# Value products around the transpose of the maxima, unread products in the head, and reordered first and last groups of the second stage

### Which function is being tuned?

```python
q = LN(x) @ Wq.T + bq;  k = ctx @ Wk.T + bk;  v = ctx @ Wv.T + bv      # split into 16 heads
score = q @ k.T + where(mask == 0, -1e10, 0)
x = x + tanh(g_xattn) * softmax(score) @ v
def ternary_linear(z, w):
    w_t = sign(w) * (abs(w) > 0.5 * mean(abs(w)))
    return z / (rms(z) + 1e-8) @ w_t.T
x = x + tanh(g_ffn) * ternary_linear(gelu(ternary_linear(LN(x), w_up)), w_down)
```

### Which lines change?

- In each half-step four of the eight heads' value products are issued before the transpose of the maxima and four behind it.
- In the head TensorE also multiplies the identity by itself in its pauses, into a part of PSUM that nobody reads. The keys' buffer is cleared by ScalarE instead of GpSimd, three of the first four key copies are issued by ScalarE instead of two, the gates are loaded from ScalarE's queue, and VectorE copies the weights behind the first mixing matrix.
- Between the stages, the second stage's norms of groups 0 to 3, the transposes of group 2 and the low part of groups 0 to 2 are issued earlier, and the statistics of group 15 later.
- In the second stage GpSimd takes the root alone, and VectorE does the three steps of the scale behind it.
- In the last groups the sums of squares stand inside the down products; the last group's down products go to other banks and don't wait for the finish before.

The semaphores' declarations, and moves of lines in VectorE's head that are told above, are left out of the diff.

```diff
                                  mask_v[b, bass.ds(g * GP, GP), :].partition_broadcast(S)).then_inc(d_ld[parity], 16)
-                if isinstance(g, int) and g == 0:
-                    sp.dma_start(gates[:, 0:1], g_xattn.partition_broadcast(P)).then_inc(d_gate, 16)
-                    sp.dma_start(gates[:, 1:2], g_ffn.partition_broadcast(P)).then_inc(d_gate, 16)
 ...
                 sp.wait_ge(s_k32, g + 1)
-                for b in (range(2, UB) if isinstance(g, int) and g == 0 else range(UB)):
+                for b in (range(3, UB) if isinstance(g, int) and g == 0 else range(UB)):
 ...
             pool.memset(nmax_hl[:, :, :, :, :], 0.0).then_inc(s_hl0, 1)
-            pool.memset(km[0][:, :, :, :, :].bitcast(F32), 0.0).then_inc(s_zero[0], 1)
 ...
                     key_columns(g + 1, 1 - parity)
+                if isinstance(g, int) and g == GROUPS - 2:
+                    ffn_norm(0, 0)
+                    ffn_norm(1, 1)
+                if isinstance(g, int) and g == GROUPS - 1:
+                    ffn_norm(3, 1)
 ...
                 if isinstance(g, int) and g == GROUPS - 2:
-                    ffn_norm(0, 0)
-                    ffn_norm(1, 1)
-                if isinstance(g, int) and g == GROUPS - 1:
                     ffn_norm(2, 0)
-                    ffn_norm(3, 1)
             groups(pool, step, GROUPS, tail=4)
-            def ffn_scale(g, parity):
 ...
-                base = g * RMS_STEPS
+            def ffn_root(g):
 ...
                 pool.wait_ge(f_ms, g + 1)
+                need(pool, f_eps, g)
                 pool.tensor_tensor(rt[:, :], mean_sq[:, :], half_exp[:, 0:GP], ALU.pow).then_inc(f_rt, 1)
-                pool.wait_ge(f_rt, base + 1)
-                pool.tensor_tensor(rt_eps[:, :], rt[:, :], rms_eps[:, :], ALU.add).then_inc(f_rt, 1)
-                pool.wait_ge(f_rt, base + 2)
-                pool.tensor_tensor(rt_inv[:, :], rt_eps[:, :], minus_one_exp[:, :], ALU.pow).then_inc(f_rt, 1)
 ...
-                pool.wait_ge(f_rt, base + 3)
-                pool.tensor_tensor(rs[parity][:, :], rt_inv[:, :], tanh_g[:, 1:2].to_broadcast([P, GP]), ALU.mult).then_inc(f_rs, 1)
 ...
                 if exists(i - 2):
-                    ffn_scale(i - 2, parity)
+                    ffn_root(i - 2)
 ...
                     ffn_norm(i + 4, parity)
+                if isinstance(i, int) and i == 1:
+                    ffn_scalars(GROUPS - 1, 1)
             residual(GROUPS * 2 - 1, 1)
-            ffn_scalars(GROUPS - 1, 1)
 ...
             act.dma_start(w_in[:, 2, :], Wv).then_inc(d_w, 16)
+            act.dma_start(gates[:, 0:1], g_xattn.partition_broadcast(P)).then_inc(d_gate, 16)
+            act.dma_start(gates[:, 1:2], g_ffn.partition_broadcast(P)).then_inc(d_gate, 16)
 ...
                 act.copy(xh[parity][:, :], ps_m[:, 0:TOK]).then_inc(f_xh, 1)
+            act.wait_ge(s_const, CONSTANTS)
+            act.activation(km[0][:, :, :, :, :].rearrange("p b u a s -> p (b u a s)"),
+                           ones[:, 0:1].to_broadcast([P, UB * UP * HQ * S]), ACT.Copy, scale=0.0).then_inc(s_zero[0], 1)
 ...
             act.wait_ge(s_zero[0], 2)
-            for b in range(2):
+            for b in range(3):
 ...
                     gelu(i, parity)
-                if exists(i + 2):
+                if exists(i + 2) and not (isinstance(i, int) and i == 0):
 ...
                     squares(i, parity)
+            ffn_hi(2, 0)
 ...
         def _(dve):
+            dve.memset(ps_o[:, 0:P], 0.0).then_inc(s_ozero, 1)
 ...
             dve.memset(bv_b[:, :, D:VC], 1.0)
-            dve.wait_ge(s_wT_ps, 2)
-            dve.tensor_copy(b_c[:, :, :].rearrange("p i a -> p (i a)"), ps_o[:, 512:512 + 2 * HQ]).then_inc(s_bc, 1)
 ...
             dve.tensor_scalar(bv_b[:, :, 0:D], bv_in[:, :, :], tanh_g[:, 0:1], None, ALU.mult)
+            dve.wait_ge(s_wT_ps, 2)
+            dve.tensor_copy(b_c[:, :, :].rearrange("p i a -> p (i a)"), ps_o[:, 512:512 + 2 * HQ]).then_inc(s_bc, 1)
 ...
                     ternary_weights()
+                if isinstance(g, int) and g == GROUPS - 1:
+                    ffn_lo(1, 1)
 ...
                 normalise(u, 0, 0)
-                if isinstance(g, int) and g == GROUPS - 1:
-                    ffn_lo(1, 1)
 ...
                     ffn_variance(g - 1, 1 - parity)
+                if isinstance(g, int) and g == GROUPS - 2:
+                    ffn_lo(0, 0)
 ...
                     take_maxima(u + 2, 0)
-                if isinstance(g, int) and g == GROUPS - 2:
-                    ffn_lo(0, 0)
 ...
             groups(dve, step, GROUPS, tail=4)
+            ffn_lo(2, 0)
 ...
             def mean_square(g):
-                need(dve, f_rt, (g - 1) * RMS_STEPS + 1)
+                need(dve, f_rt, g)
 ...
                 dve.tensor_tensor(sq_sum[:, :], sq_pair[:, 0, :], sq_pair[:, 1, :], ALU.add).then_inc(f_sqs, 1)
+            def scale(g, parity):
 ...
+                dve.wait_ge(f_rt, g + 1)
+                dve.tensor_tensor(rt_eps[:, :], rt[:, :], rms_eps[:, :], ALU.add).then_inc(f_eps, 1)
+                dve.wait_ge(f_eps, g + 1)
+                dve.reciprocal(rt_inv[:, :], rt_eps[:, :]).then_inc(f_recip, 1)
+                dve.wait_ge(f_recip, g + 1)
+                dve.tensor_tensor(rs[parity][:, :], rt_inv[:, :], tanh_g[:, 1:2].to_broadcast([P, GP]), ALU.mult).then_inc(f_rs, 1)
 ...
                 final = isinstance(g, int) and g == GROUPS - 1
+                if isinstance(g, int) and g == GROUPS - 2:
+                    dve.wait_ge(f_down, g + 1)
 ...
                         dve.wait_ge(f_last, t // 2 + 1)
-                    got = ps_s[:, P * t:P * t + P] if final and t >= 2 else ps_o[:, TOK * parity + P * t:TOK * parity + P * t + P]
+                    got = (ps_t, ps_s)[t // 2][:, P * t:P * t + P] if final else ps_o[:, TOK * parity + P * t:TOK * parity + P * t + P]
 ...
             def ffn_step(i, parity):
-                if exists(i - 2):
+                if isinstance(i, int) and i == GROUPS:
+                    square_sum(i - 1)
+                if exists(i - 2) and not (isinstance(i, int) and i == GROUPS + 1):
                     mean_square(i - 2)
-                if exists(i - 1):
+                if exists(i - 1) and not (isinstance(i, int) and i == GROUPS):
 ...
                 if exists(i - 2):
+                    scale(i - 2, parity)
+                    if isinstance(i, int) and i == GROUPS:
+                        mean_square(i - 1)
                     finish(i - 2, parity)
-                if exists(i + 2):
+                if exists(i + 2) and not (isinstance(i, int) and i == 0):
 ...
-            ffn_stats(GROUPS - 1)
-            dve.wait_ge(f_bn, GROUPS)
-            ffn_variance(GROUPS - 1, 1)
+                if isinstance(i, int) and i == 1:
+                    ffn_stats(GROUPS - 1)
+                    dve.wait_ge(f_bn, GROUPS)
+                    ffn_variance(GROUPS - 1, 1)
 ...
         def _(pe):
-            def transpose_group(g, parity):
+            def keep_busy(count):
 ...
+                for _ in range(count):
+                    pe.matmul(ps_o[:, 0:P], ident[:, :], ident[:, :], start=True, stop=True)
 ...
+            def transpose_group(g, parity, fill=0):
 ...
                 last.then_inc(s_xT_ps, 1)
+                keep_busy(fill)
 ...
                 last.then_inc(s_st, 1)
-            def weighted_values(g, parity, unit, pair):
+            def weighted_values(g, parity, unit, pair, ns=range(8)):
 ...
                 need(pe, s_attn, e - 1)
-                for n in range(HP):
+                for n in ns:
 ...
                                          prob[:, pair * 2 + b, n, :], v_b[parity][:, at:at + VW], start=True, stop=True)
-                last.then_inc(s_pv_ps, 1)
+                if ns[-1] == HP - 1:
+                    last.then_inc(s_pv_ps, 1)
 ...
             pe.wait_ge(s_const, CONSTANTS)
+            pe.wait_ge(s_ozero, 1)
+            keep_busy(8)
 ...
             last.then_inc(s_maskT_ps, 1)
+            keep_busy(4)
+            transpose_group(0, 0, 4)
+            pe.wait_ge(s_wT, 2)
+            project(0, 0)
 ...
-            transpose_group(0, 0)
-            pe.wait_ge(s_wT, 2)
-            project(0, 0)
 ...
             project_v(0, 0, 1, 1)
+            keep_busy(7)
 ...
             pe.wait_ge(s_k32, 1)
-            transpose_group(1, 1)
+            transpose_group(1, 1, 7)
 ...
                     ffn_transpose(1, 1)
-                weighted_values(g, parity, 0, 0)
+                weighted_values(g, parity, 0, 0, range(HP // 2))
                 transpose_maxima(g * 2 + 1)
+                weighted_values(g, parity, 0, 0, range(HP // 2, HP))
 ...
                     ffn_transpose(0, 0)
-                weighted_values(g, parity, 1, 0)
+                weighted_values(g, parity, 1, 0, range(HP // 2))
 ...
                     transpose_maxima(g * 2 + 2)
+                weighted_values(g, parity, 1, 0, range(HP // 2, HP))
```

(39 more changed lines are left out.)

### What did one profiled run look like?

The page is one execution under the profiler, slowest core; times in us unless marked ns, Lnnn a source line. Parts: engine busy times, 40 slices in busy tenths (PEclk is TensorE's granted clock), DMA queues, the critical chain, the costliest instruction groups (busy, mean ns, idle before and its releaser), DMA issues. The chain is left out here.

```text
span 403.9 us, 16818 instructions
## 1 busy us (share of the span) xinstructions
PE 366.2 (91%) x6616; PEld 314.0 (78%) x6616; DVE 288.2 (71%) x876; ACT 217.0 (54%) x357; POOL 254.6 (63%) x353
## 2 busy tenths in 40 slices
PE   1866999999999999999999999478699999999996
PEld 1755888888888888888888888356489898989886
DVE  8956798897897898898898887625255656465553
ACT  1424665565566566566557557213665757575750
POOL 7627365865855855855856824340879878786554
PEclk9969999999999999999999999958789999999996
DMA  5633333232332332342242012000000101010112
GB/s 151 151 91 76 81 86 80 71 95 60 82 92 52 84 97 52 80 102 52 78 104 53 17 43 56 2 2 2 2 1 28 54 26 52 26 52 28 52 32 73
DMA packets 56501, 24.40 MB, mean 60 GB/s; under 512 B 28752, under 2 KB 54288, under 8 KB 56464
## 3 DMA queue, kind: packets, MB, share of 16 engines
q1 hardware_dynamic: 55408, 23.48, 23.0%
q10 hardware_dynamic: 1056, 0.39, 0.4%
HBM read 11.27 MB, written 4.19 MB: 38 GB/s over the span
## 5 line engine op out<-in xcount | busy, mean ns | idle before, releaser
L476 ACT ACTIVATE prob<-ps_q,exp_sb 128x512 f32<-128x512 f32 x128 | 92.5, 773 | 94.2 <-PE ps_q L919 84.8
L662 DVE TENSOR_REDUCE nmax<-ps_s 128x8 f32<-128x512 f32 x128 | 82.3, 685 | 10.7 <-PE ps_s L893 7.7
L931 PE MATMUL ps_o<-v_b,prob 128*64 128x54 f32 x2048 | 73.8, 226 | 0.6 <-ACT prob L476 0.6
L931 PEld LDWEIGHTS ps_o<-v_b,prob 128*64 128x64 f32 x2048 | 65.6, 139 | 10.5 <-issue 3.3
L348 POOL TENSOR_TENSOR X<-X,attn 128x256 f32 (+1 forms) x32 | 23.4, 732 | 64.5 <-DVE attn L686 64.2
L1071 PE MATMUL ps_o<-wdT,h 128*128 128x128 f32 x496 | 61.1, 282 | 1.0 <-DVE ctx_in L829 0.9
L1071 PEld LDWEIGHTS ps_o<-wdT,h 128*128 128x128 f32 x496 | 58.2, 196 | 1.6 <-issue 1.0
L893 PE MATMUL ps_s<-km,qm 128*128 128x256 f32 x256 | 51.7, 321 | 5.0 <-issue 3.2
L893 PEld LDWEIGHTS ps_s<-km,qm 128*128 128x128 f32 x256 | 36.5, 192 | 19.3 <-DVE v_b L653 7.9
L914 PE MATMUL ps_q<-qm,km 32*64 32x256 f32 x1024 | 44.2, 402 | 5.3 <-DVE xl L733 1.6
L829 DVE SCALAR_TENSOR_TENSOR ctx_in<-ps_o,rs,X 128x128 f32<-128x128 f32 x62 | 17.5, 344 | 32.5 <-POOL rs L424 32.5
(11 more groups left out here) (132 smaller groups left out, 712.0 us busy)
## 6 DMA issues: line engine op xcount, KB each, us to landing
X<-in_x SPq DMA_DIRECT2D x16, 256.0 KB, 2.8
ctx_in<-in_ctx SPq DMA_DIRECT2D x16, 256.0 KB, 3.2
qm<-q SPq DMA_DIRECT2D x64, 64.0 KB, 2.0
km<-k SPq DMA_DIRECT2D x62, 64.0 KB, 2.0
out<-ctx_in SPq DMA_DIRECT2D x15, 256.0 KB, 2.3
mask_rep<-in_mask_BxS_ik SPq DMA_DIRECT2D x32, 64.0 KB, 3.0
wu_in<-in_L_ffn_w_up SPq DMA_DIRECT2D x1, 256.0 KB, 5.3
wd_in<-in_L_ffn_w_down SPq DMA_DIRECT2D x1, 256.0 KB, 6.2
```

Of the source, the lines that this page charges most:

```text
L476: act.activation(prob[:, b].rearrange("p n s -> p (n s)"), ps_q[:, 512 * b:512 * b + 512], ACT.Exp, scale=cols[:, 0:1], bias=cols[:, 1:2]) ...
L662: dve.tensor_reduce(nmax[:, :, :, a], ps_s[:, 512 * (a % 2):512 * (a % 2) + 512].rearrange("p (h b s) -> p h b s", h=2, b=UB), AX.X, ALU.m ...
L931: last = pe.matmul(ps_o[64 * b:64 * b + 64, 512 * pair + 64 * n:512 * pair + 64 * n + VW], prob[:, pair * 2 + b, n, :], v_b[parity][:, at: ...
```

### What were the times without the change?

| What | Value |
|---|---|
| Median of three runs | 405.8 us (405.63 to 406.14) |
| The profiled execution | 405.69 us, its span 403.9 us |
| TensorE busy | 366.2 us, 91% of the span |
| VectorE busy | 288.2 us, 71% |
| GpSimd busy | 254.6 us, 63% |
| ScalarE busy | 217.0 us, 54% |
| Mean granted TensorE clock | 0.958 of full speed |

### Faster or slower?

Faster: a run takes 4.1% less time than it did.

The changed kernel takes 388.57 us (median of 4 runs, 387.81 to 391.03), against 405.85 us before: a ratio of 0.959, with a 95% interval of 0.9551 to 0.9629. The profiled execution took 391.03 us with a span of 389.2 us, so it is the slowest of the four; its mean granted clock was 0.977, where the other three had 0.984 to 0.986. The two profiles therefore differ by 14.7 us, and the medians by 17.3 us. Two more executions of it took 390.16 and 394.83 us; the second, over 1.5% above the fastest, counts as slow, and ratios are those of fast runs.

What follows compares the result with a forecast made beforehand. The prediction took TensorE to bound the kernel. Gains of 4.5 us in the loop, 4.5 us in the gap, 3 us at the end and 1.5 us in the head sum to 13.5 us, giving 392.3 us, range 387.5 to 398 us.

Steps and rivals of the forecast that it cites:

- the loop: Attention loop: the cast and VectorE's value addition start about 0.2 us sooner; 0.15 us in some 30 half-steps, 4.5 us.
- the gap between the stages: Between the stages: TensorE's wait before group 2's transposes nearly goes, the wait for xl is partly filled; 4.5 us.
- the end: Last groups: the last group no longer waits for the finish before, and its scale comes sooner; 3 us.
- the head: Kernel's start: unread products keep the clock up from 25 to 30 us, and VectorE's shorter setup helps; 1.5 us.
- waits of 1.60 and 3.40 us: Between the stages: TensorE's last query scores waited 1.60 us for VectorE's xl, and group 2's transposes 3.40 us.
- The feared loss: Transposed maxima stop TensorE 0.2 us in 30 half-steps, unread products delay the head 3 us; about 407.5 us.

### Why was the prediction right in its direction and wrong about the largest part?

The main cause of the measured gain (405.85 to 388.57 us) is that GpSimd now does the norms of groups 0 and 1 of the second stage ahead of that step's residual and scalars. Before, TensorE stood 7.91 us for the norm of group 0, which was ready to be done but stood in GpSimd's queue behind two waits of 5.84 and 1.48 us. With this edit alone, the old kernel went from 406.26 to 393.88 us; with this edit alone undone, the changed kernel went from 388.57 to 398.79 us, and the wait was back with 7.95 us.

- **The forecast of 392.3 us and its range of 387.5 to 398 us held the time, but not for its reasons.** It was 3.7 us too high. Its sum put 4.5 us each on the loop and the gap between the stages, 3 us on the end and 1.5 us on the head. By the two traces they were 2.6, 6.9, 3.5 and 1.7 us. That the total fits is in part luck: inside the 6.9 us, a gain of 8.4 us stands against a loss of 5.4 us, and the forecast had neither.
- **The gap: the step that failed.** The forecast named waits of 1.60 and 3.40 us and said that the second nearly goes. It stayed: TensorE still waits 3.16 us there, now for ScalarE's GELU, since the transposes were not the last thing missing. The wait that did go, 7.91 us at 257 to 265 us, was not in the forecast at all, though the profile page's slice 25 shows a busy digit of 4 and the change moves those norms. It paid 8.4 us up to group 15's first query scores, net of new waits of 0.74 and 0.61 us for the split maxima. The wait of 1.60 us gave way to one of 1.49 us for the same split, which VectorE did beside a norm step on GpSimd. The two stretches from there to the first sum of squares of the second stage gained 3.9 us in all, and with the norms moved alone in the old kernel already 2.3 us.
- **A new stall was not foreseen.** Moving the scalars of group 15 into the second stage put them ahead of GpSimd's root of group 0. TensorE waited 2.67 us for the finish behind it, and the next 32 down products took 6.62 us in place of 3.84 us, 5.4 us in all. In the kernel without unread products the same wait was followed by 32 products in 3.81 us, so the stall itself is worth 2.7 us and the slower products the rest. With the scalars, and VectorE's statistics for them, put back alone the kernel took 386.3 us, and the same stretch 13.27 us in place of 18.79 us. Of this, 2.4 us were lost again just ahead, at a lower granted clock.
- **The loop: right in kind, wrong in the wait and too large.** The forecast took 0.15 us from a wait of 0.30 us before the key scores, in 30 half-steps; its half-step of 7.87 us is one of the longest, and the mean of 27 was 7.65 us. That wait is still 0.30 us. What went is 0.18 us between the value projection and the query scores (0.79 to 0.61 us from start to start), as the maxima are cast sooner. Over 27 half-steps 0.10 us each is left. With the products whole again, 27 half-steps took 206.62 us in place of 203.80 us.
- **The end: size right, cause half named.** The forecast leaned on the last group's freed wait and on an earlier scale. With the old order of the last groups the stretch from the sum of squares of group 12 to the end took 20.49 us, against 19.78 us with the new one and 23.31 us before. So the order is worth 0.7 us. The rest is put on the scale by elimination, and no run put it back alone: VectorE's reciprocal takes 0.18 us where GpSimd's power took 1.01 us, and with the new scale and the old order the last finish comes 1.0 us sooner behind its root, and the last 16 products took 1.95 us in place of 3.62 us. Before, the granted clock was 0.50 under them, behind waits of 0.93 and 0.70 us.
- **The head: size right, place wrong.** It gained 1.7 us by the two traces, but the same old head varied by 1.2 us between two traces. The unread products were to raise the clock from 25 to 30 us; it was 0.60 before and 0.50 after, behind a wait of 3.45 us for VectorE's maxima. They act earlier: without them 8 mixing products took 2.04 us in place of 1.13, 32 projection products 1.94 in place of 1.08, and the second query scores began at 41.28 us in place of 38.36 us. The kernel took 390.94 us in place of 388.57 us by the medians, a difference within the spread of the runs. With them, the first query scores still began no sooner than before (31.32 against 31.21 us), since VectorE does its statistics and masked means ahead of the maxima now. That same reorder pays one half-step later: TensorE's wait of 1.41 us for the mixing matrix at 36.90 us is gone, and the second query scores come 7.04 us behind the first, not 8.83 us.
- **The feared loss came in small.** The forecast's way to a slower kernel, put at about 407.5 us (its own terms give 407.3 us), was that TensorE waits for the split maxima in each half-step. The trace shows that wait three times only, all between the stages, with 0.74, 0.61 and 1.49 us, 2.8 us in all.

What hung together here is one in-order queue. The Trainium skill, "TensorE: Matmul & The Clock Gate", table at its head, says that GpSimdE's queue is strict FIFO. The trace agrees: the norm of group 0 started at 262.68 us, behind the residual and the scalars, though its own inputs had come earlier, and with the norm issued first it started at 246.89 us in the changed kernel, and at 250.09 us in the old one with that edit alone.

Behind most long waits TensorE's products were slower: 1.96 us for 32 value products behind the wait of 7.91 us, against 1.14 us ahead of it. The Trainium skill, "TensorE: Matmul & The Clock Gate", section "HAM oscillation — how this bites in real kernels", describes waits that bring the array back to its slower clock. The trace agrees for the wait of 7.91 us: the granted clock was 0.50 from 265 to 270 us, that is 1.2 GHz, and 1.00 in the steady groups. The wait alone doesn't settle it. Behind the wait of 2.67 us the clock was 0.50 from 294 to 300 us in the changed kernel, and behind the same wait it was 1.00 in the kernel without unread products.

What stays open: the medians put the split of the value products at 5.0 us and the traces at 2.8 us. Four runs each, with spreads of about 3 us, don't settle which is nearer. Nor is it settled what decides whether the clock falls behind a wait of 2.67 us, which is worth 2.8 us here.

### What carries over to other kernels?

Before summing small waits, list every wait of the busiest engine over the stretches that the change touches, longest first; here a slice with a digit of 4 in a row of nines stood for one wait of 7.91 us. Ask of each in-order queue what stands ahead of the item that others wait for, and whether it needs it: work that is ready goes ahead of work that waits. When an item is moved later on such a queue, check what now stands behind it, for here that gave back 5.4 us in one trace and 2.7 us in another. And when an item is moved beside another engine's short steps, look at those steps: here two of them grew from 0.2 to 0.7 and 1.0 us, ahead of products that waited for them.

### What did the runs show of the hardware?

- Unread products sped up the head although no real work was removed: with 60 rows of TensorE more (6676 against 6616), the real ones behind them ran at nearly double the pace, and the second query scores began 2.9 us sooner. What of it reaches the end isn't clear of noise (2.4 us by the medians, nothing between the profiled runs). In the windows from 10 to 15 us the granted clock reads 1.00 with and without them, while 8 products took 1.13 and 2.04 us; there the durations tell the pace and the clock's row doesn't.
- The changed kernel's time follows its clock: 387.81 us at a mean granted clock of 0.986, 390.16 us at 0.980, 391.03 us at 0.977 and 394.83 us at 0.973.
- The same wait of 2.67 us was followed by a granted clock of 0.50 in one trace (32 products in 6.62 us) and of 1.00 in another (3.81 us).
- VectorE's small steps on the maxima, 128 x 32 elements, took 0.74 us at 247.22 us and 0.97 us at 262.01 us, in place of 0.18 and 0.19 us; both ended within 0.05 us of the norm step of 1.04 us that GpSimd ran at the time. With the norms of groups 0 and 1 put back, none ran beside the first of these steps, and it took 0.18 us (at 246.33 us).
- GpSimd's power of 128 x 4 elements took 1.01 us at 289.63 us, with VectorE idle, and 1.92 us at 294.69 us, beside VectorE's addition of squares (1.22 us from 294.52 us), in the same trace; VectorE's reciprocal of the same size took 0.18 us. That the two engines hinder each other fits these rows, and no run tests it.
